# Linear attention in a decoder: the complements' branch as the first branch plus a product of v with a constant matrix

## The chip, the cores and the metric

The kernel runs on one core of one Trainium2 chip. The metric is the device time of one execution in microseconds (us); lower is better. The engines are PE (TensorE), DVE (VectorE), ACT (ScalarE), POOL (GpSimd) and SP (SyncE, which issues transfers).

## The reference

A decoder of two layers on x of 32 x 256 x 256. The change lies in one part of the second layer, the linear attention, for B = 32 batch elements of S = 256 rows and D = 256 columns, 16 heads of DH = 16:

```
q = softmax(heads(x @ Wq + bq)); k = softmax(heads(x @ Wk + bk)); v = heads(x @ Wv + bv)
comp_q = 1.0 - q;  comp_k = 1.0 - k
idx = np.pi / 2 * arange(1, m + 1) / m
feat(x) = concatenate([x * sin(idx), x * cos(idx)])
def branch(qf_, kf_):
    kv = einsum('bhld,bhlm->bhdm', kf_, v)
    z = 1.0 / maximum(einsum('bhld,bhd->bhl', qf_, kf_.sum(axis=2)), EPS)
    return einsum('bhld,bhdm,bhl->bhlm', qf_, kv, z)
attn = branch(feat(q), feat(k)) + branch(feat(comp_q), feat(comp_k))
out = attn @ Wo + bo
```

The softmax runs over the 16 columns of a head. So the inner product of 1-q with 1-k is 16-1-1+q.k, that is 14 + q.k: the numerators of the second branch are those of the first plus 14 cos(angle_i - angle_j) v, a product of v with a constant 256 x 256 matrix, and its denominators are those of the first plus the row sums of that matrix. All else of the decoder (routed experts, cross attention, a feed-forward part with convolution) stays as it is.

## The kernel before

The function linear_attention handles one batch element per step. Each engine has a list of stages with a lag in steps (0, F = 1, M = 2, O = 3), and `pipeline` calls them in the order of the list: at step s a stage with lag l works on element s - l. The first six steps are written out, then a loop of two steps runs, then the last ones are written out. Engines wait for one another by semaphores alone, and each executes its list strictly in order.

One element passes through these stages. POOL copies x (take_x); PE turns it into the bank ps_a (turn_x); ACT rounds it (copy_xt) and DVE takes the rest (rest_x, the row that writes x_t). PE makes q and k in ps_qk and v in ps_a (project), which waits for rest_x of the step before. DVE adds the bias into z (take_qk), takes the maximum of each head and subtracts it (shift); ACT takes the exponential; DVE sums, inverts and multiplies (soften, the row that writes qk). DVE takes v, POOL multiplies it by sines and cosines (scale_v). PE turns q (turn_q), ACT copies it out (copy_q), once plain and once as 1-q; ACT also writes ck = 1-k (complement). POOL multiplies both by sines and cosines (scale_q, four operations of 128x512). PE forms the sums over keys (sums, four groups, two halves of the columns by two branches, all through the two banks of ps_n1), DVE masks them into kv (take_sums), PE multiplies q with them (apply, per half h of the rows into ps_n0 and ps_n1), DVE divides (divide, once per h), POOL adds the two branches (add, once per h), PE turns the result (turn_o) and projects it (project_o), both through ps_b, which turn_q uses too; DVE adds the bias (output) and SP stores it.

ps_n1 serves both sums and numerators, so the third group of sums waits until DVE has taken the first:

```
j = m * 2 + branch
if j >= 2:
    pe.wait_ge(s_kv, KV * t + j - 1)
```

The lists that set the order:

```
pipeline(pool, B, [(M, scale_q), (0, take_x), (F, scale_v), (M, at(add, 0)), (M, at(add, 1))])
pipeline(act, B, [(M, copy_q), (O, copy_ot), (F, exponent), (0, copy_xt), (F, complement)])
pipeline(dve, B, [(F, take_qk), (F, shift), (M, take_sums), (F, take_v), (F, soften), (O, output),
                  (0, rest_x), (M, at(divide, 0)), (M, at(divide, 1))])
```

## Time and profile before

| what | value |
|---|---|
| median of 3 runs | 3961.99 us (3960.84 to 3964.42) |
| profiled execution, its own time | 3963.11 us |
| span of that execution | 3961.3 us |
| PE busy | 3130.6 us (79%) |
| DVE busy | 2764.4 us (70%) |
| ACT busy | 1705.0 us (43%) |
| POOL busy | 1524.5 us (38%) |

Busy shares are over the whole span, of which the linear attention is about a seventh; what bounds that stage is read from its own stretch. Rows in order of time give start and length in us, engine, line, operation, what is written and read, the count, and in brackets how long the engine stood idle before and what released it. Lengths of rows can overlap slightly, since an engine takes up the next instruction while the last one drains. An f32 matmul on PE shows as two rows of half the work each, so apply's 16 matmuls are x32; transposes (L2322, L2279, L2296) and the projections of q, k and v in rounded f32 show as one.

### The profile page before, as it was taken

Reading aid. Unit: us, or ns where it says so; the run is one execution under the profiler, and the core shown is the slowest. Engines: PE = TensorE matmul, PEld = TensorE weight load, DVE = VectorE, ACT = ScalarE, POOL = GpSimd, SP = SyncE. Lnnn points to the kernel's source line nnn. Section 1 sums busy time; section 2 is a strip of 40 time slices with the busy share of each in tenths; the row PEclk is TensorE's granted clock in tenths of the full one; section 3 lists DMA queues with packets and bytes.
Section 4 is the critical chain, followed back from the end, with each engine's and each line's share of the span. In section 5 each row is a group of like instructions: output and inputs, shape, how many; then the busy total and the mean of one; then the engine's idle time right before and its main releaser. Section 6 shows DMA issues by size and latency. Waiting matters only on the chain. (4 is left out here: it accounts for less than half of the span.)

```text
span 3961.3 us, 70732 instructions
## 1 busy us (share of the span) xinstructions
PE 3130.6 (79%) x20792; PEld 2712.9 (68%) x20793; DVE 2764.4 (70%) x6299; ACT 1705.0 (43%) x3483; POOL 1524.5 (38%) x1786
## 2 busy tenths in 40 slices
PE   0023555999999942999799889999799999958887
PEld 0011223999898841888699878888699999946665
DVE  2747774777776356444388778888588888859997
ACT  4542673444444311444333222222244444438887
POOL 0503663444444200343266556677322212212222
PEclk9998676999999755999899999999899999979999
DMA  3201111111222112233321200000100000000000
GB/s 128 88 5 49 47 48 53 30 31 30 25 30 30 47 44 69 92 99 101 85 59 58 66 9 16 19 16 16 41 21 20 21 20 21 15 22 17 22 21 27
DMA packets 141132, 164.07 MB, mean 41 GB/s; under 512 B 41456, under 2 KB 124016, under 8 KB 140784
## 3 DMA queue, kind: packets, MB, share of 16 engines
q1 hardware_dynamic: 119920, 105.23, 8.5%
q0 software_dynamic: 21120, 57.70, 6.1%
q8 instruction: 46, 0.75, 0.1%
q14 instruction: 46, 0.38, 0.0%
HBM read 113.60 MB, written 49.28 MB: 41 GB/s over the span
## 5 line engine op out<-in xcount | busy, mean ns | idle before, releaser
L1391 PEld LDWEIGHTS xattn_ps_o<-xattn_v,xattn_p_t 77*128 77x128 f32 x4096 | 540.5, 192 | 70.8 <-issue 1.6
L1391 PE MATMUL xattn_ps_o<-xattn_v,xattn_p_t 77*128 77x17 f32 x4096 | 494.8, 253 | 0.0
L1458 ACT ACTIVATE xattn_probs<-xattn_shifted 128x308 f32<-128x308 f32 x512 | 235.6, 460 | 366.0 <-DVE xattn_shifted L1514 365.6
L1370 PE MATMUL xattn_ps_s<-xattn_k_diag,xattn_q_t 128*128 128x308 f32 x1024 | 353.7, 428 | 1.7 <-ACT xattn_q_t L1451 1.7
L1377 PE MATMUL xattn_ps_p<-identity,xattn_probs 128*77 128x128 f32 x2048 | 319.3, 279 | 8.9 <-ACT xattn_probs L1458 8.6
L1463 ACT COPY xattn_p_t<-xattn_ps_p 77x512 f32<-77x512 f32 x512 | 291.5, 569 | 28.8 <-PE xattn_ps_p L1377 28.8
L1377 PEld LDWEIGHTS xattn_ps_p<-identity,xattn_probs 128*77 128x77 f32 x2048 | 245.2, 149 | 31.8 <-ACT xattn_probs L1458 10.8
L1512 DVE TENSOR_REDUCE xattn_top<-xattn_ps_s 128x4 f32<-128x308 f32 x256 | 121.7, 475 | 151.8 <-PE xattn_ps_s L1370 143.4
L1824 PE MATMUL chosen_ps_h<-chosen_w,chosen_x_t 128*128 x816 | 210.6, 407 | 2.2 <-DVE chosen_x_t L1906 1.8
L1294 POOL TENSOR_TENSOR xattn_k_diag<-xattn_k_t,same_head 128x616 f32<-128x616 f32 x128 | 153.9, 1224 | 137.2 <-ACT xattn_k_t L1442 136.5
L192 POOL TENSOR_TENSOR xattn_head_rstd<-xattn_head_var,minus_half 128x2 f32<-128x2 f32 x64 | 45.3, 707 | 398.5 <-DVE xattn_head_var L176 398.5
L2018 PE MATMUL shared_ps<-shared_x_t,shared_w 128*128 128x256 f32 x1536 | 197.1, 285 | 1.4 <-DVE shared_x_t L2088 1.4
L2018 PEld LDWEIGHTS shared_ps<-shared_x_t,shared_w 128*128 128x128 f32 x1536 | 191.1, 194 | 1.8 <-DVE shared_x_t L2088 1.8
L2241 POOL TENSOR_TENSOR linear_q_trig<-linear_q_t,linear_trig_rows 128x512 f32<-128x512 f32 x128 | 188.9, 1509 | 3.6 <-ACT linear_q_t L2379 3.6
L1824 PEld LDWEIGHTS chosen_ps_h<-chosen_w,chosen_x_t 128*128 128x128 f32 x816 | 149.4, 190 | 44.6 <-issue 9.5
L1507 DVE TENSOR_TENSOR xattn_shifted<-xattn_ps_s,xattn_mask 128x308 f32<-128x308 f32 x256 | 122.0, 477 | 62.2 <-PE xattn_ps_s L1370 49.5
L1370 PEld LDWEIGHTS xattn_ps_s<-xattn_k_diag,xattn_q_t 128*128 128x128 f32 x1024 | 156.5, 193 | 3.1 <-ACT xattn_q_t L1451 2.9
L192 POOL TENSOR_TENSOR xattn_tail_rstd<-xattn_tail_var,minus_half 128x2 f32<-128x2 f32 x64 | 45.2, 706 | 290.6 <-DVE xattn_tail_var L176 290.6
L1514 DVE TENSOR_TENSOR xattn_shifted<-xattn_shifted,xattn_top 128x308 f32<-128x308 f32 x256 | 147.1, 575 | 8.8
L1988 POOL DMA_INDIRECT shared_got<-chosen_rows,shared_index x128 | 132.6, 1036 | 44.7 <-issue 44.4
L1793 POOL DMA_INDIRECT chosen_xg<-x_rows,chosen_index x136 | 131.0, 963 | 43.2 <-issue 36.3
L1159 POOL DMA_INDIRECT xattn_got<-expert_rows,xattn_index x128 | 125.4, 979 | 36.2 <-issue 29.6
(422 smaller groups left out, 8298.2 us busy)
## 6 DMA issues: line engine op xcount, KB each, us to landing
chosen_rows<-chosen_o SPq DMA_DIRECT2D x68, 256.0 KB, 2.2
ternary_experts_raw<-in_L_attn_gp_w SPq DMA_DIRECT2D x8, 1024.0 KB, 4.9
x_resident<-in_x SPq DMA_DIRECT2D x32, 256.0 KB, 2.7
x_rows<-gates_x_in SPq DMA_DIRECT2D x32, 256.0 KB, 2.1
attention_rows<-linear_out SPq DMA_DIRECT2D x32, 256.0 KB, 2.1
xattn_rows<-attention_rows SPq DMA_DIRECT2D x32, 256.0 KB, 2.7
out<-conv_x_out SPq DMA_DIRECT2D x32, 256.0 KB, 2.1
expert_rows<-experts_o SPq DMA_DIRECT2D x24, 256.0 KB, 2.1
```

The lines of the kernel that those rows point to most:

```text
L1294: last = nc.gpsimd.tensor_tensor(k_diag[:, p, c, :, :], k_t[:, c, :].unsqueeze(1).to_broadcast([P, P // DH, SC]), k.same_head[:, :].unsque ...
L1370: nc.tensor.matmul(ps_s[g % 2][:, 0:GROUP * SC], q_t[:, p, c, h * P:(h + 1) * P], k_diag[:, p, c, first:first + GROUP, :], start=True, sto ...
L1377: last = nc.tensor.transpose(ps_p[g % 2][0:SC, j * P:(j + 1) * P], probs[:, g % 2, j, :], k.identity[:, :])
L1391: last = nc.tensor.matmul(ps_o[h][:, n * DV:(n + 1) * DV], p_t[0:SC, g % 2, j, :], v_sb[0:SC, p, n, :], start=True, stop=True)
L1458: nc.scalar.activation(probs[:, g % 2, :, :], shifted[:, g % 2, :, :], ACT.Exp).then_inc(s_p, 1)
L1463: nc.scalar.copy(p_t[0:SC, g % 2, :, :].rearrange("p n q -> p (n q)"), ps_p[g % 2][0:SC, :]).then_inc(s_pt, 1)
L1514: nc.vector.tensor_tensor(shifted[:, g % 2, :, :], src, top[:, g % 2, :].unsqueeze(2).to_broadcast([P, GROUP, SC]), ALU.subtract).then_inc ...
L1793: nc.gpsimd.indirect_dma_start(xg[:, p, q, :], None, x_rows, bass.IndirectOffsetOnAxis(ap=index[:, p, q:q + 1], axis=0)).then_inc(s_xg[p], 16)
L1824: last = nc.tensor.matmul(ps_h[p][q][:, :], x_t[i][:, p, q, c, :], w13[j][:, bass.ds(e * UP + c * 2 * D, 2 * D)], start=(n_term == 0), sto ...
L1988: nc.gpsimd.indirect_dma_start(got[:, p, i, :], None, rows, bass.IndirectOffsetOnAxis(ap=index[:, p, i:i + 1], axis=0)).then_inc(s_got[p], 16)
L2018: last = nc.tensor.matmul(ps[:, m * S:(m + 1) * S], w_u[i][:, u, c, m * P:(m + 1) * P], x_t[j][:, p, c, :], start=(n == 0), stop=(n == len ...
L2241: last = nc.gpsimd.tensor_tensor(qs[:, branch, trig, :, :], q_t[:, branch, :, :], trig_rows[:, trig, :].unsqueeze(1).to_broadcast([P, C, S ...
```

## The change

Branch two is no longer computed from 1-q and 1-k. The second half of sums, of scale_q and of apply, the complement on ACT and the second copy of q go. A new product far multiplies the constant matrix near (256 x 256, f32, loaded at the start) with v into a bank of its own, ps_r. divide handles both halves in one go: the denominators of branch one, those of branch two by adding near_sum, one reciprocal, their sum, and two products of 512 columns; add is one operation. turn_q has a bank of its own, ps_q; ps_n holds both groups of sums at once, then the numerators of both halves, so sums has no wait inside. v has two buffers. SP issues two more transfers, and POOL, DVE and PE wait for them.

```diff
-        ck = ph.sb("ck", [P, 2, H, D])
-        v_sb = ph.sb("v", [P, H, D])
+        v_sb = ph.sb("v", [P, 2, H, D])
+        near = ph.sb("near", [P, H, S])
+        near_sum = ph.sb("near_sum", [P, H])
...
         ps_a = ph.bank("ps_a")
         ps_b = ph.bank("ps_b")
+        ps_q = ph.bank("ps_q")
         ps_qk = ph.banks("ps_qk", 2)
-        ps_n = [ph.banks(f"ps_n{h}", 2) for h in range(H)]
+        ps_n = ph.banks("ps_n", H)
+        ps_r = ph.bank("ps_r")
...
+                sp.dma_start(near[:, :, :], row_chunks(tables["near"])).then_inc(s_ones, 16)
+                sp.dma_start(near_sum[:, :], tables["near_sum"]).then_inc(s_ones, 16)
...
-                    wait(pool, s_n, H * t)
-                    for branch in range(2):
-                        for trig in range(2):
-                            last = nc.gpsimd.tensor_tensor(qs[:, branch, trig, :, :], q_t[:, branch, :, :],
-                                                           trig_rows[:, trig, :].unsqueeze(1).to_broadcast([P, C, S]), ALU.mult)
+                    wait(pool, s_n, t)
+                    for trig in range(2):
+                        last = nc.gpsimd.tensor_tensor(qs[:, trig, :, :], q_t[:, :, :],
+                                                       trig_rows[:, trig, :].unsqueeze(1).to_broadcast([P, C, S]), ALU.mult)
                     last.then_inc(s_qs, 1)
...
-                def add(t, p, h):
-                    pool.wait_ge(s_prod, H * t + h + 1)
-                    if h == 0:
-                        wait(pool, s_ot_ps, t)
-                    nc.gpsimd.tensor_tensor(o[:, h, :], prod[:, h, 0, :, :].rearrange("p n d -> p (n d)"),
-                                            prod[:, h, 1, :, :].rearrange("p n d -> p (n d)"), ALU.add).then_inc(s_o, 1)
+                def add(t, p):
+                    pool.wait_ge(s_prod, t + 1)
+                    pool.wait_ge(s_far, t + 1)
+                    wait(pool, s_ot_ps, t)
+                    nc.gpsimd.tensor_tensor(o[:, :, :].rearrange("p h d -> p (h d)"),
+                                            prod[:, 0, :, :, :].rearrange("p h n d -> p (h n d)"),
+                                            prod[:, 1, :, :, :].rearrange("p h n d -> p (h n d)"), ALU.add).then_inc(s_o, 1)
...
-                    pe.wait_ge(s_o, H * t + H)
-
-                    pe.wait_ge(s_qt, min(t + 2, B) if isinstance(t, int) else t + 2)
+                    pe.wait_ge(s_o, t + 1)
+                    wait(pe, s_y, t)
...
-                    pe.wait_ge(s_ck, t + 1)
+                    pe.wait_ge(s_qk, t + 1)
                     pe.wait_ge(s_vs, t + 1)
 
-                    wait(pe, s_prod, H * t)
+                    wait(pe, s_prod, t)
                     for m in range(C):
-                        for branch in range(2):
-                            j = m * 2 + branch
-                            if j >= 2:
-                                pe.wait_ge(s_kv, KV * t + j - 1)
-                            for h in range(H):
-                                keys = qk[:, p, h, 1, m * P:(m + 1) * P] if branch == 0 else ck[:, p, h, m * P:(m + 1) * P]
-                                last = nc.tensor.matmul(
-                                    ps_n[1][:, branch, 0:2 * WIDE], keys, vs[:, p, h, :, m * HALF:(m + 1) * HALF, :],
-                                    start=(h == 0), stop=(h == H - 1))
-                            last.then_inc(s_kv_ps, 1)
+                        for h in range(H):
+                            last = nc.tensor.matmul(ps_n[:, m, 0:2 * WIDE], qk[:, p, h, 1, m * P:(m + 1) * P],
+                                                    vs[:, p, h, :, m * HALF:(m + 1) * HALF, :],
+                                                    start=(h == 0), stop=(h == H - 1))
+                        last.then_inc(s_kv_ps, 1)
+
+                def far(t, p):
+                    pe.wait_ge(s_v, t + 1)
+                    wait(pe, s_far, t)
+                    for h in range(H):
+                        for c in range(H):
+                            last = nc.tensor.matmul(ps_r[:, h * D:(h + 1) * D], near[:, c, h * P:(h + 1) * P],
+                                                    v_sb[:, p, c, :], start=(c == 0), stop=(c == H - 1))
+                    last.then_inc(s_r, 1)
 
                 def apply(t, p):
                     pe.wait_ge(s_qs, t + 1)
-                    pe.wait_ge(s_kv, KV * t + KV)
+                    pe.wait_ge(s_kv, C * t + C)
                     for h in range(H):
-                        wait(pe, s_prod, H * (t - 1) + h + 1)
-                        for branch in range(2):
-                            for m in range(C):
-                                for trig in range(2):
-                                    last = nc.tensor.matmul(
-                                        ps_n[h][:, branch, m * WIDE:(m + 1) * WIDE], qs[:, branch, trig, m, h * P:(h + 1) * P],
-                                        kvd[:, m, branch, trig, :, :].rearrange("p n d -> p (n d)"),
-                                        start=(trig == 0), stop=(trig == 1))
-                        last.then_inc(s_n, 1)
-
-                pipeline(pe, B, [(M, turn_q), (F, project), (O, turn_o), (M, sums), (O, project_o), (0, turn_x), (M, apply)])
+                        for m in range(C):
+                            for trig in range(2):
+                                last = nc.tensor.matmul(
+                                    ps_n[:, h, m * WIDE:(m + 1) * WIDE], qs[:, trig, m, h * P:(h + 1) * P],
+                                    kvd[:, m, trig, :, :].rearrange("p n d -> p (n d)"),
+                                    start=(trig == 0), stop=(trig == 1))
+                    last.then_inc(s_n, 1)
+
+                pipeline(pe, B, [(M, turn_q), (F, project), (O, turn_o), (M, sums), (O, project_o), (M, far), (0, turn_x), (M, apply)])
...
-                    nc.scalar.copy(q_t[:, 0, :, :].rearrange("p c n -> p (c n)"), ps_b[:, :])
-                    nc.scalar.activation(q_t[:, 1, :, :].rearrange("p c n -> p (c n)"), ps_b[:, :], ACT.Copy,
-                                         bias=1.0, scale=-1.0).then_inc(s_qt, 1)
+                    nc.scalar.copy(q_t[:, :, :].rearrange("p c n -> p (c n)"), ps_q[:, :]).then_inc(s_qt, 1)
 
                 def exponent(t, p):
                     act.wait_ge(s_shift, t + 1)
@@ -2386,17 +2397,12 @@
                     nc.scalar.activation(e[:, :, :, :].rearrange("p h i d -> p (h i d)"),
                                          z[:, :, :, :].rearrange("p h i d -> p (h i d)"), ACT.Exp).then_inc(s_exp, 1)
 
-                def complement(t, p):
-                    act.wait_ge(s_qk, t + 1)
-                    wait(act, s_kv_ps, KV * (t - 1))
-                    nc.scalar.activation(ck[:, p, :, :], qk[:, p, :, 1, :], ACT.Copy, bias=1.0, scale=-1.0).then_inc(s_ck, 1)
-
-                pipeline(act, B, [(M, copy_q), (O, copy_ot), (F, exponent), (0, copy_xt), (F, complement)])
+                pipeline(act, B, [(M, copy_q), (O, copy_ot), (F, exponent), (0, copy_xt)])
...
-                def divide(t, p, h):
-                    div.start(H * t + h)
-                    dve.wait_ge(s_n, H * t + h + 1)
-                    both = ps_n[h][:, :, 0:2 * WIDE].rearrange("p g (n d) -> p g n d", d=DV)
-                    div.link(nc.vector.tensor_scalar(den[:, :, :], both[:, :, :, DH], 1e-6, None, ALU.max))
-                    div.link(nc.vector.reciprocal(den[:, :, :], den[:, :, :]))
-
-                    wait(dve, s_o, H * (t - 1) + h + 1)
-                    nc.vector.tensor_tensor(prod[:, h, :, :, :], both[:, :, :, 0:DH],
-                                            den[:, :, :].unsqueeze(3).to_broadcast([P, 2, HEADS, DH]),
+                def divide(t, p):
+                    div.start(t)
+                    dve.wait_ge(s_n, t + 1)
+                    n = ps_n[:, :, 0:2 * WIDE].rearrange("p h (n d) -> p h n d", d=DV)
+                    nc.vector.tensor_scalar(den[:, 0, :, :], n[:, :, :, DH], 1e-6, None, ALU.max)
+                    for h in range(H):
+                        last = nc.vector.tensor_scalar(den[:, 1, h, :], n[:, h, :, DH], near_sum[:, h:h + 1], 1e-6, ALU.add, ALU.max)
+                    div.link(last)
+                    div.link(nc.vector.reciprocal(den[:, :, :, :], den[:, :, :, :]))
+                    div.link(nc.vector.tensor_tensor(both[:, :, :], den[:, 0, :, :], den[:, 1, :, :], ALU.add))
+                    div.end()
+
+                    wait(dve, s_o, t)
+                    nc.vector.tensor_tensor(prod[:, 0, :, :, :], n[:, :, :, 0:DH],
+                                            both[:, :, :].unsqueeze(3).to_broadcast([P, H, HEADS, DH]),
                                             ALU.mult).then_inc(s_prod, 1)
-                    dve.wait_ge(s_prod, H * t + h + 1)
-                    div.end()
+                    dve.wait_ge(s_r, t + 1)
+                    nc.vector.tensor_tensor(prod[:, 1, :, :, :], ps_r[:, :].rearrange("p (h n d) -> p h n d", h=H, n=HEADS),
+                                            den[:, 1, :, :].unsqueeze(3).to_broadcast([P, H, HEADS, DH]),
+                                            ALU.mult).then_inc(s_far, 1)
 
                 pipeline(dve, B, [(F, take_qk), (F, shift), (M, take_sums), (F, take_v), (F, soften), (O, output),
-                                  (0, rest_x), (M, at(divide, 0)), (M, at(divide, 1))])
+                                  (0, rest_x), (M, divide)])
...
+    near = ((DH - 2) * (trig.T.astype(np.float64) @ trig.astype(np.float64)))
     return {
+        "near": near.astype(np.float32),
+        "near_sum": near.sum(0).astype(np.float32).reshape(H, P).T,
```

What this does to the order, first on PE. One step before, from turn_q (L2322) through project (L2306, L2312), turn_o (L2279), the four groups of sums (L2338), project_o (L2287), turn_x (L2296) to apply (L2351):

```order
L2322 MATMUL linear_ps_b<-identity,linear_qk 128x128 x4
L2306 MATMUL linear_ps_qk<-linear_wqk,linear_x_t 128x512 x12
L2312 MATMUL linear_ps_a<-linear_wv,linear_x_t 128x256 x12
L2279 MATMUL linear_ps_b<-identity,linear_o 128x128 x4
L2338 MATMUL linear_ps_n<-linear_v_trig,linear_qk 128x272 x2
L2338 MATMUL linear_ps_n<-linear_v_trig,linear_ck 128x272 x2
L2338 MATMUL linear_ps_n<-linear_v_trig,linear_qk 128x272 x2
L2338 MATMUL linear_ps_n<-linear_v_trig,linear_ck 128x272 x2
L2287 MATMUL linear_ps_b<-linear_wo,linear_o_t 128x256 x4
L2296 MATMUL linear_ps_a<-identity,linear_x_in 128x128 x4
L2351 MATMUL linear_ps_n<-linear_kv,linear_q_trig 128x136 x16
```

The same step of the changed kernel, where far is L2354:

```order
L2333 MATMUL linear_ps_q<-identity,linear_qk 128x128 x4
L2317 MATMUL linear_ps_qk<-linear_wqk,linear_x_t 128x512 x12
L2323 MATMUL linear_ps_a<-linear_wv,linear_x_t 128x256 x12
L2290 MATMUL linear_ps_b<-identity,linear_o 128x128 x4
L2344 MATMUL linear_ps_n<-linear_v_trig,linear_qk 128x272 x4
L2298 MATMUL linear_ps_b<-linear_wo,linear_o_t 128x256 x4
L2354 MATMUL linear_ps_r<-linear_v,linear_near 128x256 x4
L2307 MATMUL linear_ps_a<-identity,linear_x_in 128x128 x4
L2364 MATMUL linear_ps_n<-linear_kv,linear_q_trig 128x136 x8
```

Two of four groups of sums are gone and apply is half as long; far stands between project_o and turn_x.

On DVE, one step before, from output (L2420) and rest_x (L2426) through divide (L2482 to L2486), take_qk (L2432), shift and take_sums (L2452) to take_v:

```order
L2420 TENSOR_TENSOR linear_out<-linear_ps_b,linear_bo 128x512
L2426 TENSOR_TENSOR linear_x_t<-linear_ps_a,linear_x_t 128x512
L2482 TENSOR_SCALAR linear_den<-linear_ps_n 128x32
L2483 RECIPROCAL linear_den<-linear_den 128x32
L2486 TENSOR_TENSOR linear_prod<-linear_ps_n,linear_den 128x512
L2482 TENSOR_SCALAR linear_den<-linear_ps_n 128x32
L2483 RECIPROCAL linear_den<-linear_den 128x32
L2486 TENSOR_TENSOR linear_prod<-linear_ps_n,linear_den 128x512
L2432 TENSOR_TENSOR linear_z<-linear_ps_qk,linear_bqk 128x1024
L2438 TENSOR_REDUCE linear_red<-linear_z 128x64
L2440 TENSOR_TENSOR linear_z<-linear_z,linear_red 128x1024
L2452 TENSOR_TENSOR linear_kv<-linear_ps_n,same_head 128x272 x4
```

And in the changed kernel, with divide from L2485 to L2498:

```order
L2426 TENSOR_TENSOR linear_out<-linear_ps_b,linear_bo 128x512
L2432 TENSOR_TENSOR linear_x_t<-linear_ps_a,linear_x_t 128x512
L2485 TENSOR_SCALAR linear_den<-linear_ps_n 128x32
L2487 TENSOR_SCALAR linear_den<-linear_ps_n,linear_near_sum 128x16 x2
L2489 RECIPROCAL linear_den<-linear_den 128x64
L2490 TENSOR_TENSOR linear_both<-linear_den 128x32
L2494 TENSOR_TENSOR linear_prod<-linear_ps_n,linear_both 128x512
L2498 TENSOR_TENSOR linear_prod<-linear_ps_r,linear_den 128x512
L2438 TENSOR_TENSOR linear_z<-linear_ps_qk,linear_bqk 128x1024
L2444 TENSOR_REDUCE linear_red<-linear_z 128x64
L2446 TENSOR_TENSOR linear_z<-linear_z,linear_red 128x1024
L2456 TENSOR_TENSOR linear_kv<-linear_ps_n,same_head 128x272 x2
```

The two rounds of divide have become one of six groups of rows, at the same place between rest_x and take_qk; take_sums has two operations in place of four.

## Rows read from the trace of the kernel before

**Rows 1.** Product qk, whole stage (ns min/median/max, first and last start)

```profile
L2474 DVE TENSOR_TENSOR linear_qk<-linear_exp,linear_red x32: 1225/1251/1258, 2296.7 to 2795.7; 128x1024 f32<-128x1024 f32 x32
```

**Rows 2.** Busy time by stretch: before POOL's start, the stage, another stage

```profile
core 0: us, PE busy (x) PEld busy (x) DVE busy (x) ACT busy (x) POOL busy (x), PEclk, DMA share, GB/s
2271.00:2279.00 8.00, 0.00 (x0) 0.00 (x0) 0.00 (x0) 0.21 (x1) 0.00 (x0) 0.50 0.60 197
2297.00:2797.00 500.00, 460.23 (x2827) 405.75 (x2828) 400.81 (x583) 121.25 (x185) 345.94 (x338) 0.99 0.05 15
3600.00:3700.00 100.00, 88.59 (x568) 67.03 (x567) 93.92 (x234) 83.80 (x126) 29.09 (x56) 1.00 0.07 25
```

**Rows 3.** PE in order of time through one period (start us, us, what)

```profile
2508.14 0.60 PE L2322 MATMUL linear_ps_b<-identity,linear_qk 128*128 128x128 f32 x4
2508.50 3.02 PE L2306 MATMUL linear_ps_qk<-linear_wqk,linear_x_t 128*128 128x512 f32 x12
...
2512.79 0.60 PE L2279 MATMUL linear_ps_b<-identity,linear_o 128*128 128x128 f32 x4
...
2516.57 1.18 PE L2338 MATMUL linear_ps_n<-linear_v_trig,linear_qk 128*128 128x272 f32 x4 [1.35 <-DVE linear_kv L2452]
...
2518.51 1.89 PE L2287 MATMUL linear_ps_b<-linear_wo,linear_o_t 128*128 128x256 f32 x8
2520.23 0.60 PE L2296 MATMUL linear_ps_a<-identity,linear_x_in 128*128 128x128 f32 x4
2520.67 3.87 PE L2351 MATMUL linear_ps_n<-linear_kv,linear_q_trig 128*128 128x136 f32 x32
2524.38 0.60 PE L2322 MATMUL linear_ps_b<-identity,linear_qk 128*128 128x128 f32 x4
```

**Rows 4.** DVE in order of time through the same period

```profile
2507.63 0.17 DVE L2482 TENSOR_SCALAR linear_den<-linear_ps_n 128x32 f32<-128x32 f32 x1
2507.84 0.35 DVE L2483 RECIPROCAL linear_den<-linear_den 128x32 f32<-128x32 f32 x1
...
2509.86 0.69 DVE L2486 TENSOR_TENSOR linear_prod<-linear_ps_n,linear_den 128x512 f32<-128x512 f32 x1
2511.61 1.23 DVE L2432 TENSOR_TENSOR linear_z<-linear_ps_qk,linear_bqk 128x1024 f32<-128x1024 f32 x1 [1.05 <-PE linear_ps_qk L2306]
...
2514.12 2.04 DVE L2440 TENSOR_TENSOR linear_z<-linear_z,linear_red 128x1024 f32<-128x1024 f32 x1
2516.09 0.78 DVE L2452 TENSOR_TENSOR linear_kv<-linear_ps_n,same_head 128x272 f32<-128x272 f32 x2
...
2518.71 0.44 DVE L2452 TENSOR_TENSOR linear_kv<-linear_ps_n,same_head 128x272 f32<-128x272 f32 x1 [0.48 <-PE linear_ps_n L2338]
2519.07 0.68 DVE L2461 TENSOR_TENSOR linear_v<-linear_ps_a,linear_bv 128x512 f32<-128x512 f32 x1
...
2520.91 0.55 DVE L2468 RECIPROCAL linear_red<-linear_red 128x64 f32<-128x64 f32 x1
...
2523.27 0.67 DVE L2426 TENSOR_TENSOR linear_x_t<-linear_ps_a,linear_x_t 128x512 fp32r<-128x512 f32 x1
```

**Rows 5.** The subtraction into z over the whole stage (its line)

```profile
L2440 DVE TENSOR_TENSOR linear_z<-linear_z,linear_red x32: 1224/1822/2052, 2292.6 to 2788.4; 128x1024 f32<-128x1024 f32 x32
```

**Rows 6.** POOL in order of time, same period, from three narrow windows

```profile
2510.64 0.73 POOL L2260 TENSOR_TENSOR linear_o<-linear_prod 128x256 f32<-128x256 f32 x1 [0.79 <-DVE linear_prod L2486]
...
2513.81 3.48 POOL L2241 TENSOR_TENSOR linear_q_trig<-linear_q_t,linear_trig_rows 128x512 f32<-128x512 f32 x2
...
2515.04 2.26 POOL L2241 TENSOR_TENSOR linear_q_trig<-linear_q_t,linear_trig_rows 128x512 f32<-128x512 f32 x1
```

**Rows 7.** The start of the stage: POOL, DVE and PE in order of time

```profile
2279.06 1.21 POOL L2232 COPY linear_x_in<-x_resident 128x512 f32<-128x512 f32 x2 [12.42 <-DMA linear_trig_cols<-in_trig_cols]
...
2283.79 0.69 DVE L2426 TENSOR_TENSOR linear_x_t<-linear_ps_a,linear_x_t 128x512 fp32r<-128x512 f32 x1 [1.84 <-ACT linear_x_t L2373]
...
2284.62 0.77 PE L2306 MATMUL linear_ps_qk<-linear_wqk,linear_x_t 128*128 128x512 f32 x1 [1.49 <-DVE linear_x_t L2426]
```

More of the change, by code:

```diff
@@ L2134, in linear_attention @@
     F, M, O = 1, 2, 3
-    KV = C * 2
     with Phase(nc, "linear") as ph:
@@ L2154, in linear_attention @@
         qk = ph.sb("qk", [P, 2, H, 2, D])
-        ck = ph.sb("ck", [P, 2, H, D])
-        v_sb = ph.sb("v", [P, H, D])
+        v_sb = ph.sb("v", [P, 2, H, D])
+        near = ph.sb("near", [P, H, S])
+        near_sum = ph.sb("near_sum", [P, H])
         vs = ph.sb("v_trig", [P, 2, H, 2, HEADS, DV])
-        q_t = ph.sb("q_t", [P, 2, C, S])
-        qs = ph.sb("q_trig", [P, 2, 2, C, S])
-        kvd = ph.sb("kv", [P, C, 2, 2, HALF, DV])
-        den = ph.sb("den", [P, 2, HEADS])
-        prod = ph.sb("prod", [P, H, 2, HEADS, DH])
+        q_t = ph.sb("q_t", [P, C, S])
+        qs = ph.sb("q_trig", [P, 2, C, S])
+        kvd = ph.sb("kv", [P, C, 2, HALF, DV])
+        den = ph.sb("den", [P, 2, H, HEADS])
+        both = ph.sb("both", [P, H, HEADS])
+        prod = ph.sb("prod", [P, 2, H, HEADS, DH])
         o = ph.sb("o", [P, H, D])
@@ L2193, in linear_attention @@
         s_kv = ph.sem("kv")
+        s_r = ph.sem("near_ps")
         s_n = ph.sem("numerators")
@@ L2196, in linear_attention @@
         s_prod = ph.sem("prod")
+        s_far = ph.sem("prod_near")
         s_o = ph.sem("o")
@@ L2246, in scale_v @@
                     pool.wait_ge(s_v, t + 1)
-                    wait(pool, s_kv_ps, KV * (t - 1))
+                    wait(pool, s_kv_ps, C * (t - 1))
                     for h in range(H):
@@ L2251, in scale_v @@
                             last = nc.gpsimd.tensor_tensor(
[L2252 removed]
+                                vs[:, p, h, trig, :, 0:DH], v_sb[:, p, h, :].rearrange("p (n d) -> p n d", n=HEADS),
                                 trig_cols[:, h, trig:trig + 1].unsqueeze(2).to_broadcast([P, HEADS, DH]), ALU.mult)
                     last.then_inc(s_vs, 1)
[L2256 to L2261 removed]
+                def add(t, p):
[5 more added lines that the diff above has]
+                                            prod[:, 1, :, :, :].rearrange("p h n d -> p (h n d)"), ALU.add).then_inc(s_o, 1)
                 pool.wait_ge(s_w, n_w)
[L2264 to L2265 removed]
+                pool.wait_ge(s_ones, 48)
+                pipeline(pool, B, [(M, scale_q), (0, take_x), (F, scale_v), (M, add)])
             @block.tensor
@@ L2317, in turn_q @@
                     pe.wait_ge(s_qk, t + 1)
-                    wait(pe, s_y, t - 1)
+                    wait(pe, s_qt, t)
                     for c in range(C):
                         for h in range(H):
-                            last = nc.tensor.transpose(ps_b[:, c * S + h * P:c * S + (h + 1) * P],
+                            last = nc.tensor.transpose(ps_q[:, c * S + h * P:c * S + (h + 1) * P],
                                                        qk[:, p, h, 0, c * P:(c + 1) * P], k.identity[:, :])
@@ L2445, in take_sums @@
                     for m in range(C):
-                        for branch in range(2):
-                            j = m * 2 + branch
-                            dve.wait_ge(s_kv_ps, KV * t + j + 1)
-                            if j == 0:
-                                wait(dve, s_n, H * t)
-                            nc.vector.tensor_tensor(
-                                kvd[:, m, branch, :, :, :],
-                                ps_n[1][:, branch, 0:2 * WIDE].rearrange("p (g n d) -> p g n d", g=2, d=DV),
-                                k.same_head[:, :].unsqueeze(1).unsqueeze(3).to_broadcast([P, 2, HALF, DV]),
-                                ALU.mult).then_inc(s_kv, 1)
+                        dve.wait_ge(s_kv_ps, C * t + m + 1)
+                        if m == 0:
+                            wait(dve, s_n, t)
+                        nc.vector.tensor_tensor(
+                            kvd[:, m, :, :, :], ps_n[:, m, 0:2 * WIDE].rearrange("p (g n d) -> p g n d", g=2, d=DV),
+                            k.same_head[:, :].unsqueeze(1).unsqueeze(3).to_broadcast([P, 2, HALF, DV]),
+                            ALU.mult).then_inc(s_kv, 1)
                 def take_v(t, p):
                     dve.wait_ge(s_v_ps, t + 1)
-                    wait(dve, s_vs, t)
-                    nc.vector.tensor_tensor(v_sb[:, :, :], ps_a[:, :].rearrange("p (h d) -> p h d", h=H),
+                    wait(dve, s_vs, t - 1)
+                    wait(dve, s_r, t - 1)
+                    nc.vector.tensor_tensor(v_sb[:, p, :, :], ps_a[:, :].rearrange("p (h d) -> p h d", h=H),
                                             bv[:, :].unsqueeze(1).to_broadcast([P, H, D]), ALU.add).then_inc(s_v, 1)
@@ L2469, in soften @@
                     dve.wait_ge(s_soft, t + 1)
-                    wait(dve, s_kv_ps, KV * (t - 1))
+                    wait(dve, s_kv_ps, C * (t - 1))
                     wait(dve, s_qt_ps, t - 1)
-                    wait(dve, s_ck, t - 1)
                     nc.vector.tensor_tensor(grouped(qk[:, p, :, :, :]), grouped(e[:, :, :, :]),
```

9 lines of the change are left out of this document (3 added, 6 removed).

## The prediction

> **What bounds the kernel now.** The stage that is changed runs from about 2269 to 2823 us of the profiled execution, one batch element after another, 32 in all. I read first the row of the product qk: it runs 32 times, from 2296.7 to 2795.7 us [rows 1]. That is 31 periods in 499.0 us, a mean of 16.09 us each, and the time of the stage is these periods plus a fill and a drain. Then the busy times over that stretch: PE 460 of 500 us (92%), DVE 401, POOL 346, ACT 121, with a granted clock of 0.99 [rows 2].
>
> Then one period in order of time, from 2508.14 to 2524.38 us (16.24 us, a little over the mean). On PE the reader is to see that rows follow one another with one hole: the third of the four sums waits 1.35 us for DVE [rows 3]. Everything else on PE is work, 14.9 us of it. On DVE there are three holes, the first 1.05 and the last 0.48 us, all ended by PE [rows 4]. So PE is the bound, with one wait behind DVE's long chain z, maximum, subtraction, first sums.
>
> A row that will matter: the subtraction into z (L2440) takes between 1.22 and 2.05 us [rows 5]. In the period shown it starts at 2514.12 [rows 4], in the middle of POOL's third product of scale_q, which had started at 2513.81; the fourth starts at 2515.04 and lasts 2.26 us in place of about 1.24 [rows 6]. The subtraction's 2.04 us are 0.92 us up to 2515.04 and 1.12 us of its own. So, in this trace, a DVE subtraction that starts inside a POOL operation stands until that one is over, and then POOL stands. The Trainium skill, "SBUF — State Buffer", section "Who interferes with whom", says the same of a DVE instruction with two SBUF inputs against a GpSimd instruction that reads SBUF: whoever is first holds the shared port for the whole instruction. By a reading of mere bandwidth sharing the price would not depend on where in the POOL operation the subtraction starts, and halving scale_q would not change it; by the rows the phase decides, which is why it is a rival below.
>
> **PE after the change.** From starts of rows [rows 3]: the last two sums take 18.51-16.57 = 1.94 us and go (two of four groups), with the wait of 1.35 us. Of apply, 24.38-20.67 = 3.71 us, half the matmuls go: -1.86. The new product far is four f32 matmuls of 128x256, as many and as wide as project_o's (eight rows in the trace, each matmul is two of them), which take 20.23-18.51 = 1.72: +1.72. So the change removes 3.80 us of work and a wait, and puts back nearly half of that work. Together 16.24-1.35-1.94-1.86+1.72 = 12.81 us. PE is no longer the bound if another cycle is longer than that.
>
> **DVE after the change.** Call X the start of the row x_t (rest_x). In the new order, as in the old, the next step's product into ps_qk waits for the end of x_t, and z waits for that product. Link by link:
> - x_t takes 0.69 us, and PE's first matmul starts 0.14 us behind its end (2283.79+0.69 to 2284.62) [rows 7].
> - From the start of that product (2508.50) to z (2511.61) it is 3.11 us [rows 3, 4]. So z starts at X+3.93 (I count 0.68 for x_t).
> - From z to the subtraction's start, 2514.12-2511.61 = 2.51.
> - The subtraction, S: unhindered 1.15 (1.22 less the 0.07 by which rows overlap), up to 1.97 in this period.
> - Two sums into kv, the second and third pair gone: 0.34+0.36 = 0.70 (the pair lasts 0.78, and v starts 0.36 behind the last kv, 2519.07-2518.71).
> - From v to the next x_t, 2523.27-2519.07 = 4.20 [rows 4]: v, a reduction, the reciprocal, qk, the output.
>
> The sum is 3.93+2.51+S+0.70+4.20 = 11.34+S.
>
> Beside that chain lies divide. Before, it runs from 2507.63 to 2509.86+0.69: 2.92 us, two rounds [rows 4]. After: three small tensor_scalars instead of two, one reciprocal of 64 columns, a small addition, and two products of 512. I take 0.48 for the three small ones (0.17 for one now), 0.59 for the reciprocal (0.55 with 64 columns, at 2520.91 [rows 4]), 0.38 for the addition with its wait in the loop, 0.60 and 0.69 for the products: 2.74. The trace has no small tensor_scalar with a pointer and no such addition; bounds are 2.4 (the three for the price of one) and 3.6 (each new small one at 0.35, the time a dependent reciprocal takes here). Since divide starts at X+0.60 and z cannot start before X+3.93, anything up to 3.3 is hidden by PE's product. Without that cover it would cost 2.74 whole.
>
> **S follows from POOL.** The far product ends at X+0.60+2.74 = X+3.34; add starts 0.08 later. It is one operation of 512 columns, which I price like one scale_q operation, 1.24 us (2513.81 to 2515.04 [rows 6]); bounds are 0.6 (the plain copy of 512, 1.21 for two [rows 7]) and 1.46 (two of 0.73 [rows 6]). The two remaining operations of scale_q then start at X+4.65 and X+5.88, and the second ends at X+7.12. The subtraction starts at X+6.44, stands 0.68 us, and the sums start 1.05 us behind (2516.09-2515.04): S = 1.73. The period is 11.34+1.73 = 13.07 us. Its bounds are 12.49 by this chain alone (no meeting), which PE lifts to 12.81, and 11.34+1.24+1.05 = 13.63 (the whole operation to wait for).
>
> What is late next? turn_o needs add's end at X+4.65 and stands on PE behind the projections; from the product's start to turn_o it was 12.79-8.50 = 4.29 [rows 3], so X+0.82+4.29 = X+5.11: 0.46 us to spare. The two sums end at about X+7.6, where DVE is done with the subtraction only at X+8.2. project_o, far and turn_x (1.72, 1.72 and 0.44) follow until about X+11.3, apply until X+13.2, before the next divide at X+13.7. PE has 12.81 of 13.07 us to do: it is the second bound, only 0.26 us behind.
>
> The complement rows on ACT and one of its two copies go, and turn_o no longer waits for copy_q, since it has a bank of its own: ACT, 121 us busy in 500 [rows 2], was waiting, so nothing. POOL has half of scale_q less and is no bound either.
>
> **The ends.** Two transfers are added, 256 KB and 1 KB, and POOL, DVE and PE wait for them. In the eight us ahead of POOL's start, 197 GB/s were moved [rows 2]; 262 KB at that rate is 1.3 us, and POOL's start at 2279.06 was ended by the last of the old ones [rows 7]. I add 1.3 us, with bounds of 0 and 2.5. In the drain scale_q is 2.5 us shorter, but far and the later add take most of it back: -0.7. In the first period PE is cold and only the wait for the later sums goes: 2.3 of gain, not 3.0, so another +0.7.
>
> **The sum.** 31 x (16.09-13.07) = 93.6 us less, +1.3, -0.7, +0.7: 92.3 us. The profiled execution took 3963.11 us, so 3870.8; it lies 1.1 us above the median of 3961.99, so 3869.7, and I say 3870. What a measurement tells from no change is 0.2%, 8 us.
>
> **Rivals.**
> 1. The forecast: DVE's chain with a partial meeting on the port, periods of 12.95 to 13.63. From 3866 to 3887. Chance 0.55.
> 2. The subtraction does not meet scale_q, or meets its end only: then DVE's chain is 12.49 to 12.81 and PE is the bound again, without holes, at 12.81 to 12.95. That is 8 us less at the most: 3862. It needs add to end 0.4 us sooner than I have it, or 0.56 us later: then it is the first operation that is just ending at X+6.44. Since the wait jumps from 1.2 to 0 there, both signs of a small error lead here. Chance 0.24.
> 3. DVE or turn_o later: if divide takes over 3.3 us, z starts later, and add pushes turn_o and the sums, on a PE with nothing to spare. At 13.8 us, divide 3.5 with the subtraction's longest wait, it saves 31 x 2.29 = 71 us: 3892. For it: of the 2.92 us of the old divide, the rows (0.17, 0.35 and 0.69 us a round) fill 2.42 and the waits between dependent rows 0.5; the new one has small dependent rows as well. Against: the slack of 0.59. Chance 0.15.
> 4. Slower: PE loses its clock. PE is granted the lower of its two levels, 1.2 GHz, when it stands for DVE in every period, as in the start of the stage. Against it: the stretch with 92% PE work and a wait of 1.35 us a period is at 0.99, another stage with 88.6% at 1.00 [rows 2], and the new load is 12.81/13.07 = 98%. If it happened, PE's 12.81 would become up to 25.6 and the period with it, 31 x 9.5 = 295 us more: 4257. It decides from a PE period over 16.09, a factor of 1.26. Chance 0.02. The Trainium skill, "TensorE: Matmul & The Clock Gate", section "HAM oscillation — how this bites in real kernels", has waits between groups of matmuls bring the clock down; the rows with waits of 1.35 us at 0.99 do not show it here.
> 5. The change does nothing to be measured: a wait that I do not see, such as apply waiting for kv and scale_q at once, holds the period at 16. Against: scale_q would end at X+7.1, four us ahead of apply. Within 8 us of before, 3962. Chance 0.04.
>
> **How the numbers follow.** The time is that of case 1. Its own range is 3866 to 3887. Cases 2 and 3 together widen it to 3858 to 3894, with the transfers' bounds and the shorter chain of the written-out steps in it; what is left out is cases 4 and 5 and some of 3, under 0.2. Faster by over 0.2% are cases 1 to 3 (0.94), within it case 5 (0.04), slower case 4 (0.02).
>
> **What would show it.** In the changed kernel's profile: the product qk 32 times, 13.1 us apart; PE at about 98% at a clock of 1.00, with one wait of some 0.3 us a period, ahead of the projections, ended by x_t, and none ahead of the sums; far at 1.72 us; z still waits for PE, for some 0.6 us; the subtraction at 1.8 us. It would be wrong if PE's idle time stood ahead of turn_o (add late), if the far product on DVE ended after the projection, or if the subtraction went back to 1.22 and PE had no holes (then 3862).

## The result, and the profile after

The changed kernel takes 3867.72 us (3865.65 to 3869.66) against 3962.68 of before: a ratio of 0.9756, 95% interval 0.9744 to 0.9768, 95 us less. 3870 was predicted. The profiled execution took 3867.74 us. Every ratio in this document is of undisturbed executions; one of e3_one_bank's ten, at 4551.79 us and a granted clock of 0.73, was not, and no number is taken from it.

In rows of a whole line the three numbers behind the count are the shortest, median and longest length in ns. In rows of a stretch the third number from the end is the granted clock, as a share of full speed. The row of the product qk, which answers to [rows 1], and the stretch that answers to the stage's in [rows 2]:

```profile
L2477 DVE TENSOR_TENSOR linear_qk<-linear_exp,linear_red x32: 1224/1250/1253, 2295.1 to 2697.5; 128x1024 f32<-128x1024 f32 x32
```

```profile
2297.00:2697.00 400.00, 396.08 (x2323) 350.01 (x2322) 368.73 (x547) 86.12 (x122) 261.26 (x245) 1.00 0.05 19
```

402.4 us in 31 periods are 12.98 each (13.07 predicted), and PE is busy in 99% of the stretch at a granted clock of 1.00. The same period in order of time, DVE, for [rows 4]:

```profile
2491.51 0.67 DVE L2432 TENSOR_TENSOR linear_x_t<-linear_ps_a,linear_x_t 128x512 fp32r<-128x512 f32 x1
2492.11 0.17 DVE L2485 TENSOR_SCALAR linear_den<-linear_ps_n 128x32 f32<-128x32 f32 x1
2492.20 0.36 DVE L2487 TENSOR_SCALAR linear_den<-linear_ps_n,linear_near_sum 128x16 f32<-128x16 f32 x2
2492.60 0.55 DVE L2489 RECIPROCAL linear_den<-linear_den 128x64 f32<-128x64 f32 x1
2493.19 0.19 DVE L2490 TENSOR_TENSOR linear_both<-linear_den 128x32 f32<-128x32 f32 x1
2493.41 0.69 DVE L2494 TENSOR_TENSOR linear_prod<-linear_ps_n,linear_both 128x512 f32<-128x512 f32 x1
2494.02 0.68 DVE L2498 TENSOR_TENSOR linear_prod<-linear_ps_r,linear_den 128x512 f32<-128x512 f32 x1
2495.29 1.22 DVE L2438 TENSOR_TENSOR linear_z<-linear_ps_qk,linear_bqk 128x1024 f32<-128x1024 f32 x1 [0.58 <-PE linear_ps_qk L2317]
...
2497.80 1.88 DVE L2446 TENSOR_TENSOR linear_z<-linear_z,linear_red 128x1024 f32<-128x1024 f32 x1
2499.60 0.77 DVE L2456 TENSOR_TENSOR linear_kv<-linear_ps_n,same_head 128x272 f32<-128x272 f32 x2
2500.30 0.68 DVE L2465 TENSOR_TENSOR linear_v<-linear_ps_a,linear_bv 128x512 f32<-128x512 f32 x1
...
2504.49 0.68 DVE L2432 TENSOR_TENSOR linear_x_t<-linear_ps_a,linear_x_t 128x512 fp32r<-128x512 f32 x1
```

The reader sees one hole left on DVE, ahead of z, where there were three; from x_t to x_t, 2491.51 to 2504.49, is the period. PE, for [rows 3]:

```profile
2491.59 0.60 PE L2333 MATMUL linear_ps_q<-identity,linear_qk 128*128 128x128 f32 x4
2492.28 2.97 PE L2317 MATMUL linear_ps_qk<-linear_wqk,linear_x_t 128*128 128x512 f32 x12
...
2496.52 0.60 PE L2290 MATMUL linear_ps_b<-identity,linear_o 128*128 128x128 f32 x4
2496.96 2.00 PE L2344 MATMUL linear_ps_n<-linear_v_trig,linear_qk 128*128 128x272 f32 x8
2498.80 1.89 PE L2298 MATMUL linear_ps_b<-linear_wo,linear_o_t 128*128 128x256 f32 x8
2500.52 1.89 PE L2354 MATMUL linear_ps_r<-linear_v,linear_near 128*128 128x256 f32 x8
2502.25 0.60 PE L2307 MATMUL linear_ps_a<-identity,linear_x_in 128*128 128x128 f32 x4
2502.68 2.02 PE L2364 MATMUL linear_ps_n<-linear_kv,linear_q_trig 128*128 128x136 f32 x16
2504.54 0.60 PE L2333 MATMUL linear_ps_q<-identity,linear_qk 128*128 128x128 f32 x4
```

From turn_q (2491.59) to the projection it is 0.69 us, which was 0.36 without a wait: PE stands 0.33 us for x_t, and the projection starts 0.10 behind x_t's end. Nothing stands ahead of the sums. POOL, for [rows 6]:

```profile
2494.84 1.29 POOL L2270 TENSOR_TENSOR linear_o<-linear_prod 128x512 f32<-128x512 f32 x1 [3.38 <-DVE linear_prod L2494]
2496.10 2.50 POOL L2251 TENSOR_TENSOR linear_q_trig<-linear_q_t,linear_trig_rows 128x512 f32<-128x512 f32 x2
2498.54 1.61 POOL L2243 COPY linear_x_in<-x_resident 128x512 f32 x1
```

The subtraction starts at 2497.80, in scale_q's second operation, which is over at about 2498.55. The subtraction is itself over 1.13 us later, and the copy x_in behind scale_q takes 1.61 us in place of 0.6.

Between the two profiled executions the 95.3 us of span split so: ahead of the stage -2.1; from its first transfer to the first qk 27.9 to 28.4, +0.5; 31 periods 499.0 to 402.4, -96.6; from the last qk to the next stage's first transfer 27.7 to 28.8, +1.1; behind it +1.8. The first and the last of these lie outside the changed stage.

### The profile page after: what moved, and what is told of

Read it like the earlier page. It is cut to its first block and busy times, and to the rows that moved or that the text cites. A ratio compares the mean times of both kernels' runs of the same rounds, so it can differ in the third digit from the quotient of the medians.

```text
span 3866.0 us, 69123 instructions
## 1 busy us (share of the span) xinstructions
PE 3061.7 (79%) x20266; PEld 2657.1 (69%) x20281; DVE 2733.2 (71%) x6267; ACT 1666.6 (43%) x3419; POOL 1439.0 (37%) x1690
## 5 line engine op out<-in xcount | busy, mean ns | idle before, releaser
L1463 ACT COPY xattn_p_t<-xattn_ps_p 77x512 f32<-77x512 f32 x512 | 290.9, 568 | 28.1 <-PE xattn_ps_p L1377 27.9
L1914 DVE TENSOR_TENSOR chosen_hidden<-chosen_silu,chosen_ps_h 128x256 f32<-128x256 f32 x136 | 57.3, 421 | 111.6 <-ACT chosen_silu L1875 111.6
```

Source lines behind the costliest of these rows:

```text
L1463: nc.scalar.copy(p_t[0:SC, g % 2, :, :].rearrange("p n q -> p (n q)"), ps_p[g % 2][0:SC, :]).then_inc(s_pt, 1)
```

## The experiments

The theory: each period has two cycles of nearly equal length, DVE's chain (x_t, projection, z, subtraction, kv, v, qk, 12.98 us) and PE's work (12.62), and the subtraction stands for the rest of one POOL operation. Rivals: PE alone bounds; or POOL and DVE share the port (their common way into SBUF) by bandwidth, so that both run slower while they overlap. Times are compared as ratios to the kernel before on the same chip; the changed kernel's is 0.9756.

**e1_far_half, e6_far_rounded: less work on PE.**

```diff
-                        for c in range(H):
+                        for c in range(1):
...
-                                                    v_sb[:, p, c, :], start=(c == 0), stop=(c == H - 1))
+                                                    v_sb[:, p, c, :], start=(c == 0), stop=True)
```

> Leaves out half of the new product: far runs its first two of four f32 matmuls, so PE has 0.86 us less to do in each of the 31 periods. Theory (DVE's chain x_t, projection, z, subtraction, v, qk bounds the period at 12.98 us and PE stands some 0.35 us behind it): the period stays 12.98, the time 3868 within 3 us. Rival (PE still bounds): 31 x 0.86 = 27 us less, 3841.

```diff
-        v_sb = ph.sb("v", [P, 2, H, D])
+        v_sb = ph.sb("v", [P, 2, H, D], F32R)
+        near_r = ph.sb("near_r", [P, H, S], F32R)
...
-                            last = nc.tensor.matmul(ps_r[:, h * D:(h + 1) * D], near[:, c, h * P:(h + 1) * P],
+                            last = nc.tensor.matmul(ps_r[:, h * D:(h + 1) * D], near_r[:, c, h * P:(h + 1) * P],
...
+                nc.scalar.copy(near_r[:, :, :], near[:, :, :]).then_inc(s_w_rounded, 1)
```

> The product far in one pass of rounded f32 (v and the matrix rounded) instead of f32: four matmuls of about 0.12 us in place of 1.72 us together, 1.24 us less PE work a period. Theory: DVE's chain holds the period at 12.98, 3868 within 3 us. Rival (PE bounds): 31 x 1.24 = 38 us less, 3830.

Measured: ratios of 0.9750 (0.9733 to 0.9767) and 0.9758 (0.9741 to 0.9775), mean periods of 12.98 and 12.99 us. e1 leaves out half of the new product. Neither the 0.86 us that e1 takes off PE nor the 1.12 of e6 (from the start of project_o to that of turn_x it is 2.33 us in place of 3.45; 1.24 less was expected) moves the period. So PE's work isn't what holds it.

**e2_far_twice: more work on PE.**

```diff
-                    for h in range(H):
+                    for h in [i % H for i in range(2 * H)]:
```

> Does far twice over, 1.72 us more PE work a period, nothing else changed. Theory: PE, with 12.62 us of work now, gets 14.34 and becomes the bound, all but the 0.35 us of slack shows: periods of 14.35 to 14.6, 43 to 50 us more, 3911 to 3918. Rival (PE has much room, the bound is far away on DVE): less than 20 us more. Rival (each us on PE costs a us): 53 us more, 3921.

Measured: 0.9868 (0.9851 to 0.9885), 3913.02 us, mean period 14.30, in the loop 14.35, which is 12.62 + 1.72 within 0.01. PE's slack is 0.36 us, as the theory has it.

**e3_one_bank, e3b_one_bank: the old sharing of the sums' bank.**

```diff
                     for m in range(C):
+                        if m > 0:
+                            pe.wait_ge(s_kv, C * t + m)
                         for h in range(H):
-                            last = nc.tensor.matmul(ps_n[:, m, 0:2 * WIDE],
+                            last = nc.tensor.matmul(ps_n[:, 0, 0:2 * WIDE],
...
-                            kvd[:, m, :, :, :], ps_n[:, m, 0:2 * WIDE].rearrange(...),
+                            kvd[:, m, :, :, :], ps_n[:, 0, 0:2 * WIDE].rearrange(...),
```

> Undoes one part of the change, the banks of the sums: the second group of sums uses the bank of the first and waits until DVE has taken it. Theory: PE then stands for DVE's subtraction and first kv; from the start of the projection 7.85 us to that kv, 7.1 us for the second sums, project_o, far, turn_x, apply, turn_q: periods of 14.95 us, 61 us more, 3929 within 6. Rival (with DVE the bound such a wait on PE is hidden): 3868 to 3875.

> The kernel of e3_one_bank once more, for its profile at an undisturbed clock: its time came out at 1.0017 of before, some 100 us over the changed kernel, not 61. Theory as it was (PE stands for the subtraction and the first kv, periods of 14.95 us) gives 3929. What could make it more: a subtraction that stands longer for POOL (at most 0.5 us a period, 15.45), or a PE clock that the longer wait brings down (then the granted clock of the stage is below 1.00 and project takes over 3.0 us).

Measured: 1.0017 (1.0004 to 1.0030) and 1.0014 (1.0003 to 1.0025): all of the gain is gone. The mean period of e3b is 16.09 us, not 14.95. PE in order of time through two waits, and busy times of three stretches and two whole periods (the third number from the end is the granted clock):

```profile
2500.31 1.08 PE L2346 MATMUL linear_ps_n<-linear_v_trig,linear_qk 128*128 128x272 f32 x4
2503.42 1.18 PE L2346 MATMUL linear_ps_n<-linear_v_trig,linear_qk 128*128 128x272 f32 x4 [2.03 <-DVE linear_kv L2458]
2504.44 1.89 PE L2298 MATMUL linear_ps_b<-linear_wo,linear_o_t 128*128 128x256 f32 x8
...
2515.27 1.08 PE L2346 MATMUL linear_ps_n<-linear_v_trig,linear_qk 128*128 128x272 f32 x4
2518.38 1.83 PE L2346 MATMUL linear_ps_n<-linear_v_trig,linear_qk 128*128 128x272 f32 x4 [2.03 <-DVE linear_kv L2458]
2520.00 2.98 PE L2298 MATMUL linear_ps_b<-linear_wo,linear_o_t 128*128 128x256 f32 x8
```

```profile
2350.00:2450.00 100.00, 87.75 (x479) 75.57 (x478) 77.03 (x114) 16.93 (x25) 53.41 (x50) 0.93 0.05 16
...
2520.00:2523.00 3.00, 3.00 (x10) 2.47 (x9) 2.72 (x4) 0.00 (x0) 1.56 (x3) 0.63 0.00 0
2527.00:2535.00 8.00, 5.98 (x36) 4.97 (x34) 7.10 (x11) 1.52 (x3) 5.22 (x4) 1.00 0.00 0
...
2503.42:2518.38 14.96, 12.93 (x77) 11.29 (x77) 12.34 (x18) 2.82 (x5) 8.61 (x9) 1.00 0.05 18
2518.38:2535.02 16.64, 14.60 (x76) 12.43 (x76) 12.36 (x18) 2.81 (x5) 8.61 (x9) 0.90 0.05 16
```

PE waits 2.03 us for kv in both periods. Behind the second wait the sums take 1.83 us where they took 1.18, project_o 2.98 where it took 1.89, and the granted clock of that stretch is 0.63: part of it runs at the lower of the two levels. From wait to wait that period takes 16.64 us at a mean clock of 0.90. The one before, with the same wait and a clock of 1.00 throughout, takes 14.96, which is the 14.95 of the theory. Through the loop three periods of 16.64 and one of 14.96 alternate. So the 1.1 us a period that the theory lacked are the clock's, and this is the mechanism of the prediction's fourth rival, in another kernel.

**e4_take_x_first, e7_rounded_take_x: scale_q 0.6 us later.**

```diff
-                pipeline(pool, B, [(M, scale_q), (0, take_x), (F, scale_v), (M, add)])
+                pipeline(pool, B, [(0, take_x), (M, scale_q), (F, scale_v), (M, add)])
```

> POOL copies x ahead of scale_q, so scale_q starts 0.6 us later and its first operation is just ending when DVE's subtraction starts, 6.3 us behind x_t. Theory (the subtraction stands until the running POOL operation is over): the subtraction falls from 1.8 to about 1.3 us, DVE's chain to 12.43, PE's 12.6 to 12.8 is the bound: 6 to 11 us less, 3857 to 3862. Rival (the two share the port by bandwidth, so more overlap costs more or the same): the subtraction stays at 1.8 or longer, 3868.

> e4's order on POOL together with e6's rounded product far, which alone changed nothing. Theory: with PE at 11.4 us DVE's chain shows, 12.43 us with the subtraction at 1.3: 17 us less, 3851. Rival (bandwidth sharing on the port): 3868.

Measured: 0.9763 (0.9746 to 0.9779) and 0.9748 (0.9731 to 0.9765): a miss in time, both as the changed kernel. In the profile of e4 the subtraction takes 1.22 and 2.36 us in turn and the periods are 12.36 and 13.85 us, mean 13.09; in e7 it is 1.23 and 2.29, mean period 12.90. DVE and POOL in e4, where the subtraction is short:

```profile
2530.23 1.22 DVE L2446 TENSOR_TENSOR linear_z<-linear_z,linear_red 128x1024 f32<-128x1024 f32 x1
```

```profile
2529.04 3.55 POOL L2251 TENSOR_TENSOR linear_q_trig<-linear_q_t,linear_trig_rows 128x512 f32<-128x512 f32 x2
```

The same two in the period behind it:

```profile
2542.95 2.36 DVE L2446 TENSOR_TENSOR linear_z<-linear_z,linear_red 128x1024 f32<-128x1024 f32 x1
```

```profile
2541.73 2.50 POOL L2251 TENSOR_TENSOR linear_q_trig<-linear_q_t,linear_trig_rows 128x512 f32<-128x512 f32 x2
```

scale_q starts at 2529.04, and its second operation would start some 1.24 us later, at 2530.28; the subtraction comes at 2530.23, just ahead, and takes 1.22 us, and scale_q's two take 3.55 in place of 2.50. In the next period it starts 1.22 us behind scale_q's start in place of 1.19, and takes 2.36, a whole operation of 1.24 and its own 1.12, while scale_q takes its plain 2.50. So both extremes of the wait exist, and their mean, 1.79, is close to the 1.82 of the changed kernel. Bandwidth sharing is out, since a shift of 0.03 us gives the one or the other, and so is my sum for e4, which took the early side for all periods.

**e5_rest_x_first, e8_rounded_rest_x: x_t ahead of output.**

```diff
-                pipeline(dve, B, [..., (F, soften), (O, output), (0, rest_x), (M, divide)])
+                pipeline(dve, B, [..., (F, soften), (0, rest_x), (O, output), (M, divide)])
```

> DVE writes x_t ahead of output instead of behind it, so the next projection starts 0.6 us sooner in DVE's chain and the output lies beside it. Theory: DVE's chain is 0.6 shorter, and as divide, add and scale_q move by 0.6 against the subtraction, that one falls to about 1.3 as well: 11.8; PE bounds at 12.65 to 12.9 (turn_o may wait 0.2 for add): 3 to 10 us less, 3858 to 3865. Rival (the chain does not run through x_t, but is DVE's plain load): DVE's load is unchanged, 3868.

> e5's order on DVE (x_t ahead of output) with e6's rounded far. e5 alone gave a mean period of 12.83 us, with the subtraction at 1.23, 1.79, 2.24 and 2.35 us in turn. Theory (two cycles and the port): PE has 11.4 us, DVE's chain is 10.6 us and the subtraction from start to kv, 1.15 to 2.3: periods between 11.75 and 12.9, a mean near 12.4, 18 us less than the changed kernel, 3850. Rival (something else than PE or this chain holds e5's 12.83): 12.83, 3863.

Measured: 0.9741 (0.9724 to 0.9757), mean period 12.83, with single ones between 11.8 and 13.6; with the rounded far 0.9717 (0.9704 to 0.9731), mean 12.44, with 11.78 and 13.17 in turn as the subtraction takes 1.23 and 2.35. DVE then waits 0.07 us a period for PE on average, where it was 0.64 in the changed kernel: what is left is DVE's own work and its standing for POOL. So x_t ahead of output is a gain once PE's work is out of its way; alone it is no clear gain.

**e10_split, e11_rounded_rest_x_split: smaller operations on POOL.**

```diff
-                        last = nc.gpsimd.tensor_tensor(qs[:, trig, :, :], q_t[:, :, :], ...)
+                        for c in range(C):
+                            last = nc.gpsimd.tensor_tensor(qs[:, trig, c, :], q_t[:, c, :], trig_rows[:, trig, :], ALU.mult)
```

> scale_q as four POOL operations of 256 columns, about 0.62 us each, in place of two of 512. Theory (the subtraction stands for the rest of one POOL operation): it waits 0.62 us at most in place of 1.24, so it takes 1.2 to 1.8 us; DVE's chain is 12.3 to 12.95, PE's 12.62: a mean period of 12.65 to 12.95, 1 to 10 us less, 3858 to 3867. Rival (the port is shared by bandwidth): the subtraction stays at 1.8 and the period at 12.98, 3868.

> e8 with e10's smaller POOL operations. Theory: with PE at 11.4 us DVE's 10.6 and 1.15 to 1.77 for the subtraction give 11.75 to 12.4, mean 12.0: 30 us less than the changed kernel, 3838. Rival (bandwidth sharing): as e8.

Measured: e10 0.9739 (0.9725 to 0.9752); its subtraction takes 1.41 and 1.49 us, and every period of the loop is 12.62 to 12.64, which is PE's 12.62. PE bounds again: its rows follow one another without a wait, and from turn_q to the projection it is 0.35 us, against 0.36 before the change. By its time e10 can't be told from the changed kernel, since the intervals overlap; the 11 us of 31 periods are seen in the profile alone (what lies ahead of the stage differs by up to 10 us between executions: the first qk stands at 2295.1 in the changed kernel's and at 2300.3 in e10's). e11: 0.9689 (0.9676 to 0.9702), 3842.5 us, period 12.23. It beats both kernels. PE in e10 first, from turn_q to turn_q, then the subtraction in e11 and the product qk behind it:

```profile
2492.18 0.60 PE L2333 MATMUL linear_ps_q<-identity,linear_qk 128*128 128x128 f32 x4
2492.53 2.98 PE L2317 MATMUL linear_ps_qk<-linear_wqk,linear_x_t 128*128 128x512 f32 x12
...
2504.80 0.60 PE L2333 MATMUL linear_ps_q<-identity,linear_qk 128*128 128x128 f32 x4
```


```profile
2512.63 1.38 DVE L2450 TENSOR_TENSOR linear_z<-linear_z,linear_red 128x1024 f32<-128x1024 f32 x1
...
2517.06 1.59 DVE L2481 TENSOR_TENSOR linear_qk<-linear_exp,linear_red 128x1024 f32<-128x1024 f32 x1
```

The product qk now takes 1.59 us in place of 1.25: it meets more of scale_v, which starts later. It too has two SBUF inputs, and 1.59 is its own 1.12 and 0.47 of one of scale_v's operations (an estimate by the lengths above). A part of what the subtraction gave is given back there.

**e12_rounded_rest_x_after: no meeting.**

```diff
                     wait(pool, s_n, t)
+                    pool.wait_ge(s_shift, min(t + 2, B) if isinstance(t, int) else t + 2)
```

> e8 with POOL's scale_q held back until DVE's subtraction of the same step is done, so the two never meet. Theory: the subtraction is 1.23 us in every period, DVE's chain 11.75: 31 x 1.23 = 38 us less than the changed kernel, 3830; scale_v is pushed back by 1 us and may hold DVE's product qk by up to 0.5 us, then 3845. Rival (the subtraction's length has another cause than POOL): it stays near 1.8, 3850.

Measured: 0.9749 (0.9734 to 0.9764), mean period 12.84, longer than e8's 12.44. The subtraction takes 1.22 or 1.23 us in all 32 periods, so its length is POOL's doing. But the time did not follow:

```profile
2526.40 2.52 POOL L2253 TENSOR_TENSOR linear_q_trig<-linear_q_t,linear_trig_rows 128x512 f32<-128x512 f32 x2 [2.97 <-DVE linear_z L2451]
2528.86 0.61 POOL L2244 COPY linear_x_in<-x_resident 128x512 f32 x1
...
2529.52 0.66 PE L2310 MATMUL linear_ps_a<-identity,linear_x_in 128*128 128x128 f32 x4 [1.08 <-POOL linear_x_in L2244]
...
2530.83 0.69 DVE L2437 TENSOR_TENSOR linear_x_t<-linear_ps_a,linear_x_t 128x512 fp32r<-128x512 f32 x1 [0.24 <-ACT linear_x_t L2391]
...
2532.23 3.02 PE L2320 MATMUL linear_ps_qk<-linear_wqk,linear_x_t 128*128 128x512 f32 x12
```

take_x stands behind scale_q on POOL, and turn_x on PE now waits 1.08 us for it, then x_t 0.24 us for ACT. The projection starts only at 2532.23, 0.71 us behind x_t's end: it is turn_x, with apply and turn_q behind it on PE, that holds it. So a new cycle bounds, from the subtraction through scale_q, take_x, turn_x, apply and the projection to the next z. A wait in POOL's list holds what is behind it too; I had counted scale_v and not take_x.

## Why the prediction was right

- PE's work: 12.81 predicted, 12.62 measured. The four groups and the new product came as priced (far 2500.52 to 2502.25, 1.73). The hole ahead of the third sums was 1.51 us from row to row, and I had taken out the 1.35 in brackets.
- DVE's chain: x_t to z 3.78 us against 3.93, since the projection starts 0.10 behind x_t and z 3.01 behind the projection's start. From v to x_t 4.19 against 4.20.
- divide: 2492.11 to 2494.70, 2.59 against 2.74, hidden as said. The three small tensor_scalars came as priced, 0.49 against 0.48; the addition took 0.22 in place of 0.38.
- S: from the subtraction to kv 1.80 and, in the other parity, 1.70; 1.73 was predicted. This was the term with the widest bounds, and it came out since both sides moved together: with x_t at X, scale_q starts at X+4.59 against X+4.65 and the subtraction at X+6.29 against X+6.44. e4 and e5 show how near another phase was, 2.36 or 1.22: right in mechanism, but that the phase held still at a middle value was luck.
- The fill: POOL's start, from the stage's first transfer, went from 10.23 to 11.51 us, +1.3 as said; at the first qk only 0.5 are left, as the first projection took 4.42 us in place of 5.38 (its granted clock was 0.66 and not 0.52).
- The drain is the term with the wrong sign: -0.7 predicted, +1.1 measured. PE stands for add twice in it, 3.81 and 4.10 us, where it stood 2.18 and 2.27 before, and the eight rows of sums behind the first wait take 3.31 us in place of 2.00, at a granted clock of 0.59. The later add was named in the prediction and priced too low; the clock was no term of it.
- First period: 16.3 to 13.47, 2.8 of gain and not 2.3.
- The sum: the periods gave 96.6 us, the first one included, against 92.9 predicted; the fill took 0.5 against 1.3, the drain took 1.1 where 0.7 of gain was predicted, and 0.3 came from outside the stage. So 3870 is near 3867.7 partly because the drain's error lay against the periods'.
- Rivals: rival 2 (PE bounds at 12.81) is the state of e10, at 12.63. Rival 4 did not come here, where PE stands some 0.35 us a period, but in e3b.

## What to carry to other kernels

Sum up every cycle that closes within a period, not only the busiest engine: here removing work from PE made DVE's chain the bound, 0.36 us above PE's work. More work off PE (e1, e6) then gained nothing, and a shorter subtraction (e10) gained 0.34 us a period and ended at PE. Where a DVE subtraction of two SBUF tiles meets POOL, its length is set by what is left of one POOL operation, so smaller POOL operations cap it (1.50 us in e10 against 1.88). And before a wait is put into an engine's list, name what stands behind it in that list.
